# Node pass, token pass and experts of a graph block: the order of evictions, the residual carried in the token rows, ten routing batches, and unread products ahead of the first turned tile

### What does this kernel compute?

```python
xn = _layernorm(x)
x = x + gnn0(xn, W, ...) + mix0(xn)      # gnn0 needs xn @ W[r] for 8 relations r
x = x + ffn0(_layernorm(x))
xn = _layernorm(x)
x = x + gnn1(xn, ...) + mix1(xn)
tokens = _layernorm(x)
# moe(tokens): 8 experts, the best two of each token
logits = tokens @ router_w.T
rw, re = top_k(softmax(logits), 2)
rw = rw / max(rw.sum(-1), 1e-12)
combine = zeros((N, 8)); combine[arange(N)[:, None], re] = rw
out = tokens
for e in range(8):
    h = gelu(tokens @ w1[e] + b1[e], approximate=False)
    y = h @ w2[e] + b2[e]
    out = out + combine[:, e:e + 1] * y
return x + out
```

### What does the change do?

Node pass: ScalarE copies the next turned tile out between the third and the fourth bank of the tile before. Token pass: tokens plus input are no longer written; instead a row carries a scale and a shift by which the same sum is got back from the token. There are ten batches, on odd steps up to two scatters are issued, TensorE turns a tile before it takes the router's products of the one before, and fourteen products of 512 columns whose results nobody reads stand ahead of the first turned tile. Experts: in the first half ScalarE makes token plus input from the row, VectorE adds the weighted expert output to it, and the rows are written, not added, to the output. The second half adds as before.

```diff
 PAD_DST = 8191
 EPS = 1e-5
 NE = 8
-XW = C + 3
-BATCH = (8, 8, 8, 7, 6, 5, 4, 3)
+XW = C + 5
+BATCH = (4, 5, 6, 7, 7, 6, 5, 4, 3, 2)
 NBT = len(BATCH)
 BFIRST = tuple(sum(BATCH[:b]) for b in range(NBT))
 BMAX = max(BATCH)
...
         c_veps = ar.take(NT)
         c_rstd = ar.take(NT)
         c_shift = ar.take(NT)
-        c_both = ar.take(NT)
+        c_inv = ar.take(NT)
         posf = ar.take(BMAX * 2).rearrange("p (t k) -> p t k", k=2)
         pos = ar.take(NT * 2, I32).rearrange("p (t k) -> p t k", k=2)
         after_c = ar.at
...
                     first = (k * RH + NE * CAPT + j) * P
                     sp.dma_start(xs_d[first:first + P, :], zero_t).then_inc(sem(f"x4_zero{k}"), 16)
             for t in range(NT):
-                sp.wait_ge(*upto("c_x34", t + 1))
-                r = rows_of(t)
-                sp.dma_start(out[t * P:t * P + r, :], c_x34[t % 8][0:r, :]).then_inc(sem(f"s_out{t % 8}"), 16)
+                sp.wait_ge(*upto("c_x4", t + 1))
                 if t % 5 == 2 and t // 5 < NE:
                     sp.dma_start(w1_sb[:, t // 5, :, :], w1[t // 5, :, :].rearrange("(k p) n -> p k n", p=P)).then_inc(sem("w_moe_in"), 16)
                 if t % 5 == 4 and t // 5 < NE:
...
             def give(t):
                 if t in BFIRST:
-                    pool.wait_ge(*upto("r_pos", BFIRST.index(t) + 1))
+                    b_ = BFIRST.index(t)
+                    pool.wait_ge(*upto("c_back", 2 * (QUAD_OF[BFIRST[b_] + BATCH[b_] - 1] + 1)))
+                    pool.wait_ge(*upto("r_pos", b_ + 1))
                 scatter(t, 0)
             given, waiting = 0, []
...
                 for b_ in range(NBT):
                     if u == route_at(b_) + 4:
                         waiting += range(BFIRST[b_], BFIRST[b_] + BATCH[b_])
-                if waiting:
-                    give(waiting.pop(0))
-                    given += 1
+                for _ in range(1 + u % 2):
+                    if waiting:
+                        give(waiting.pop(0))
+                        given += 1
             for t in range(given, NT):
                 give(t)
+
+            def write_out(h):
+
+                pool.indirect_dma_start(
+                    out=out[:, :], out_offset=bass.IndirectOffsetOnAxis(ap=s_x[h].bitcast(I32)[:, C:C + 1], axis=0),
+                    in_=s_y[h % 4], in_offset=None, bounds_check=N - 1, oob_is_err=False).then_inc(sem(f"s_yout{h % 4}"), 16)
             def add_out(h):
...
             for t in range(SPB):
                 scatter(t, 1)
-            for j in range(8):
-                pool.wait_ge(*upto(f"s_out{j}", 16 * len(range(j, NT, 8))))
             for q in range(NSH):
                 pool.wait_ge(*upto("s_y", q + 1))
-                add_out(q % SPB)
+                write_out(q % SPB)
                 if q + SPB < NT:
                     scatter(q + SPB, 1)
             for j in range(4):
...
             if phase_end(act):
                 return
+            def evict(t_, s_, b_):
+                act.wait_ge(*upto(f"n0_y_mm{b_}", t_ + 1))
+                act.activation(ysb[s_][:, 512 * b_:512 * b_ + 512], bank[b_][:, :], ACT.Copy).then_inc(sem("n0_y_act"), 1)
+
+            def keep_turned(t_, s_, n_):
+                act.wait_ge(*upto("n0_t", t_ + 1))
+                if due(t_ - 1):
+                    act.wait_ge(*upto("n0_y_mm3", t_ - 1))
+                if due(16 * n_):
+                    act.wait_ge(*upto(f"n0_xnt_out{s_}", 16 * n_))
+                act.activation(xnt[s_], bank[4][:, 0:C], ACT.Copy).then_inc(sem("n0_xnt"), 1)
+                act.wait_ge(*upto("n0_xnt", t_ + 1))
+                alone(act)
+                act.dma_start(tile(xnt_d, t_), xnt[s_]).then_inc(sem(f"n0_xnt_out{s_}"), 16)
+
             for t, s, n in skewed(act):
-                if s[0] is not None:
-                    t_, s_, n_ = s
-                    if due(16 * n_):
-                        act.wait_ge(*upto(f"n0_y_out{s_}", 16 * n_))
-                    for b_ in range(4):
-                        act.wait_ge(*upto(f"n0_y_mm{b_}", t_ + 1))
-                        act.activation(ysb[s_][:, 512 * b_:512 * b_ + 512], bank[b_][:, :], ACT.Copy).then_inc(sem("n0_y_act"), 1)
+                if s[0] is None:
+                    keep_turned(*t)
+                    continue
+                t_, s_, n_ = s
+                if due(16 * n_):
+                    act.wait_ge(*upto(f"n0_y_out{s_}", 16 * n_))
+                for b_ in range(3):
+                    evict(t_, s_, b_)
                 if t[0] is not None:
-                    t_, s_, n_ = t
-                    act.wait_ge(*upto("n0_t", t_ + 1))
-                    if due(t_ - 1):
-                        act.wait_ge(*upto("n0_y_mm3", t_ - 1))
-                    if due(16 * n_):
-                        act.wait_ge(*upto(f"n0_xnt_out{s_}", 16 * n_))
-                    act.activation(xnt[s_], bank[4][:, 0:C], ACT.Copy).then_inc(sem("n0_xnt"), 1)
-                    act.wait_ge(*upto("n0_xnt", t_ + 1))
-                    alone(act)
-                    act.dma_start(tile(xnt_d, t_), xnt[s_]).then_inc(sem(f"n0_xnt_out{s_}"), 16)
+                    keep_turned(*t)
+                evict(t_, s_, 3)
             for s in range(2):
                 act.wait_ge(*upto(f"n0_xnt_out{s}", 16 * (NT // 2 + 1 - s)))
             if phase_end(act):
...
                 return
             for _, (ta, tb, tc), u in first_tiles():
                 if ta is not None:
-                    act.wait_ge(*upto("c_small", 2 * (QUAD_OF[ta] + 1)))
-                    if due(ta - 7):
-                        act.wait_ge(*upto(f"s_out{ta % 8}", 16 * (ta // 8)))
-                    act.activation(c_x34[ta % 8], acc[:, ta, :], ACT.Identity, scale=c_both[:, ta:ta + 1], bias=c_shift[:, ta:ta + 1]).then_inc(sem("c_x34"), 1)
-                    act.wait_ge(*upto("c_x34", ta + 1))
+                    act.wait_ge(*upto("c_small", QUAD_OF[ta] + 1))
                     act.activation(acc[:, ta, :], acc[:, ta, :], ACT.Identity, scale=c_rstd[:, ta:ta + 1], bias=c_shift[:, ta:ta + 1]).then_inc(sem("c_x4"), 1)
                 if tb is not None:
                     act.wait_ge(*upto("c_x4_t", tb + 1))
...
                     act.activation(s_w1[h % 4], own, ACT.Copy).then_inc(sem("s_w1"), 1)
                     if due(q):
                         activate(q - 1, (h + SPB - 1) % SPB, ex[h])
+                    if k == 0:
+                        act.wait_ge(*upto(f"s_in{h}", 16 * (i + 1)))
+                        if due(q - 3):
+                            act.wait_ge(*upto("s_y", q - 3))
+                        act.activation(s_u[h % 4], s_x[h][:, 0:C], ACT.Identity, scale=s_x[h][:, C + 3:C + 4], bias=s_x[h][:, C + 4:C + 5]).then_inc(sem("s_u"), 1)
             activate(NST - 1, SPB - 1, windows(act, NST + 1, 1, tile_exp, NE - 1)[0])
             phase_end(act)
...
                         sl = slice(QFIRST[q], QFIRST[q] + QUAD[q])
                         dve.wait_ge(*upto("c_rstd", q + 1))
                         dve.scalar_tensor_tensor(c_shift[:, sl], c_mv[:, sl, 0], -1.0, c_rstd[:, sl], ALU.mult, ALU.mult).then_inc(sem("c_small"), 1)
-                        dve.tensor_tensor(c_both[:, sl], c_rstd[:, sl], rdeg[:, sl], ALU.add).then_inc(sem("c_small"), 1)
+                        dve.tensor_tensor(acc_rows[:, sl, C + 4], c_mv[:, sl, 0], rdeg[:, sl], ALU.mult).then_inc(sem("c_back"), 1)
+                        chain(dve.reciprocal(c_inv[:, sl], c_rstd[:, sl]))
+                        chain(dve.tensor_tensor(c_inv[:, sl], c_inv[:, sl], rdeg[:, sl], ALU.mult))
+                        dve.tensor_scalar(acc_rows[:, sl, C + 3], c_inv[:, sl], 1.0, None, ALU.add).then_inc(sem("c_back"), 1)
                 if t is not None:
                     q = QUAD_OF[t]
                     dve.bn_stats(c_stats[t % 2], acc[:, t, :]).then_inc(sem("c_st"), 1)
...
                 dve.wait_ge(*upto("s_t", q + 1))
                 if due(q - 3):
                     dve.wait_ge(*upto(f"s_yout{h % 4}", 16 * ((q - h % 4) // 4)))
-                dve.tensor_scalar(s_y[h % 4], s_t[h % 4], s_x[h][:, C + 1 + k:C + 2 + k], None, ALU.mult).then_inc(sem("s_y"), 1)
+                if k == 0:
+                    dve.wait_ge(*upto("s_u", q + 1))
+                    dve.scalar_tensor_tensor(s_y[h % 4], s_t[h % 4], s_x[h][:, C + 1:C + 2], s_u[h % 4], ALU.mult, ALU.add).then_inc(sem("s_y"), 1)
+                else:
+                    dve.tensor_scalar(s_y[h % 4], s_t[h % 4], s_x[h][:, C + 2:C + 3], None, ALU.mult).then_inc(sem("s_y"), 1)
             dve.wait_ge(*upto("w_moe_in", 16 * (2 + 2 * NE)))
             dve.wait_ge(*upto("r_tiles", 3))
...
             if phase_end(pe):
                 return
+            w1_warm = rc3[:, 0:22, :].rearrange("p w r -> p (w r)")[:, 0:512]
+
             def ranks(b_):
                 pe.wait_ge(*upto("r_sel", b_ + 1))
...
```

(18 more changed lines are left out.)

### What does the profiler show before the change?

One profiled execution on the slowest core, in us unless ns is written; L12 is line 12 of the kernel. 1 busy time (PEld: TensorE's weight loads), 2 busy tenths in 40 slices (PEclk: granted clock), 3 DMA queues, 4 the chain that ended last, 5 costly groups with the idle time before them and its releaser, 6 DMA issues.

```text
span 5433.3 us, 94896 instructions
## 1 busy us (share of the span) xinstructions
PE 3995.7 (74%) x18384; PEld 2852.2 (52%) x18385; DVE 2561.7 (47%) x8043; ACT 1642.8 (30%) x3940; POOL 3376.6 (62%) x3577
## 2 busy tenths in 40 slices
PE   4999677777767777775989667677766666666678
PEld 2444456555655555554557445455544444444557
DVE  6888556666655566664874322222211111111535
ACT  0222122222200000000223444445444444444534
POOL 0000677777777777776101577777777777776577
PEclk8999888899899898887999898999888888887599
DMA  2333454555555555554214433333333333334566
GB/s 80 144 137 144 135 138 140 141 142 140 144 152 158 154 161 159 160 154 128 76 65 152 128 112 112 112 111 113 112 112 112 113 113 113 112 109 119 155 120 106
DMA packets 399085, 691.23 MB, mean 127 GB/s; under 512 B 96624, under 2 KB 275616, under 8 KB 392020
## 3 DMA queue, kind: packets, MB, share of 16 engines
q0 software_dynamic: 171360, 435.98, 29.2%
q10 hardware_dynamic: 135244, 125.67, 7.9%
q1 hardware_dynamic: 92392, 128.55, 7.6%
HBM read 559.36 MB, written 130.78 MB: 127 GB/s over the span
## 4 chain that ended last, share of the span: by engine, by line
POOL 47%; issue 25%; PE 19%; DMA 5%; DVE 2%; ACT 1%; SPq 1%; POOLq 1%; ACTq 0%; DVEq 0%
POOL arena L713 46%; PE bank L2093 7%; DMA arena<-y_table,arena 2%; PE bank L2260 2%; PE bank L2310 2%; PE bank L2251 2%; PE bank L2004 1%; PE bank L2449 1%; DMA out_x<-arena 1%; PE bank L2417 1%; PE bank L2458 1%; PE bank L2322 1%; POOL out_x L987 1%; PE bank L2072 0%; PE bank L2241 0%
## 5 line engine op out<-in xcount | busy, mean ns | idle before, releaser
L2110 PE MATMUL bank<-arena 128*128 x7040 | 2073.7, 448 | 1098.5 <-SPq L533 888.8
L2110 PEld LDWEIGHTS bank<-arena 128*128 128x128 f32 x7040 | 1496.7, 221 | 1554.5 <-issue 1328.9
L713 POOL DMA_INDIRECT arena<-y_table,arena x1564 | 1496.7, 957 | 495.5 <-issue 463.8
L713 POOL DMA_INDIRECT arena<-z_table,arena x1564 | 1483.7, 949 | 493.0 <-issue 472.0
L1485 DVE TENSOR_TENSOR acc<-acc,bank 128x256 f32 x880 | 367.0, 417 | 1229.1 <-PE bank L2110 1211.0
L1180 ACT ACTIVATE arena<-iota,dl_t 128x128 f32<-128x128 f32 x1768 | 558.6, 387 | 272.6 <-PE bank L2378 267.1
L1529 DVE TENSOR_SCALAR arena<-iota,dl_t,arena 128x128 f32<-128x128 f32 x1764 | 498.4, 358 | 61.2 <-DVE arena L1524 33.3
L1184 ACT ACTIVATE arena<-arena,ones 128x512 f32<-128x512 f32 x442 | 318.9, 721 | 313.8 <-PE bank L2110 275.9
L2093 PE MATMUL bank<-arena 128*128 128x512 f32 x784 | 383.7, 612 | 40.5 <-ACT arena L1033 40.5
L917 POOL TENSOR_TENSOR arena<-arena,mhalf 128x1 f32<-128x1 f32 x49 | 27.3, 557 | 497.6 <-DVE arena L1415 497.6
L1500 DVE TENSOR_SCALAR arena<-arena,node_at 128x512 bf16<-128x512 uint16 x443 | 167.4, 378 | 325.2 <-DMA arena<-dst_rows 312.8
(11 more groups left out here) (397 smaller groups left out, 4981.3 us busy)
## 6 DMA issues: line engine op xcount, KB each, us to landing
arena<-dst_rows ACTq DMA_DIRECT2D x444, 128.0 KB
y_table<-arena SPq DMA_DIRECT2D x49, 1024.0 KB, 4.3
arena<-xn_t ACTq DMA_DIRECT2D x196, 128.0 KB
arena<-y_table,arena POOLq DMA_INDIRECT x1564
arena<-z_table,arena POOLq DMA_INDIRECT x1564
arena<-xn_by_expert SPq DMA_DIRECT2D x112, 129.5 KB, 2.5
xn_t<-arena ACTq DMA_DIRECT2D x98, 128.0 KB, 3.3
slice_weights_t<-arena ACTq DMA_DIRECT2D x49, 256.0 KB, 2.0
```

Source lines behind the costliest of these rows:

```text
L713: pool.indirect_dma_start(out=ring[:, at_:at_ + C], out_offset=None, in_=table, in_offset=bass.IndirectOffsetOnAxis(ap=idx_s[:, k:k + 1], ...
L2110: last = mm(bank[h % 2][:, 0:C], lhs[:, j, :], rows_, start=j == 0, stop=j == GRP - 1)
```

### How fast was the old version?

| what | value |
|---|---|
| median of 3 runs | 5434.48 us (5433.63 to 5435.35) |
| the profiled execution's own time | 5435.07 us |
| its span in the profile | 5433.3 us |
| mean granted clock of TensorE | 0.888 of full speed |
| busy: PE, DVE, ACT, POOL | 3995.7, 2561.7, 1642.8, 3376.6 us |
| stretch 250 to 330 us (node pass): PE, DVE, POOL busy, clock | 73.49, 66.83, 7.20 of 80 us, 1.00 |
| stretch 5050 to 5100 us (token pass): PE, DVE, ACT, POOL busy, clock | 40.22, 31.15, 36.26, 31.02 of 50 us, 0.50 |
| stretch 5200 to 5250 us (first half of the experts): PE, POOL busy, clock | 37.82, 40.25 of 50 us, 0.97 |
| stretch 5350 to 5400 us (second half): PE, POOL busy, clock | 47.55, 36.69 of 50 us, 1.00 |

### Did it help?

The edit saved 1.0% of the run time.

The changed kernel takes 5378.4 us in the median (5377.04 to 5379.14), the kernel before 5434.06 us beside it: ratio 0.9898 with a 95% interval of 0.9882 to 0.9913, 55.7 us less. The profiled execution took 5379.14 us, its span is 5377.3 us.

A forecast was written before the change was run, and what follows sets the result against it. Each stage had its own limit: TensorE's wait, then VectorE, in the node pass; GpSimd in the changed token pass and the experts' first half. 5434 - 37 - 22 - 12 = 5363 us, range 5330 to 5398 us.

The forecast's parts named there:

- Node pass: Node pass: TensorE's 40.5 us idle for ScalarE's turned copy should go with an earlier copy, VectorE following closely; 37 us taken.
- Token pass: Token pass: swapping turning and router's products hides a 22.2 us copy wait, GpSimd then limits at 63 us; 22 us taken.
- Experts: Experts' first half: GpSimd sets the pace; a write issued like a scatter would give 23 us; half, 12 us, taken.
- The unread products: Start of token pass: the clock may rise after these products, but GpSimd then limits at 63 us; no separate size.
- The feared loss: Token pass and experts: paired scatters delay powers, 34 us; ScalarE's new operation adds 34 us; about 5465 us, slower chance 0.03.

### Why was the prediction near, and where its terms were off?

The forecast was 5363 us with a range of 5330 to 5398 us; the kernel took 5378.4 us against 5434.06 us before. The main cause of the 55.7 us is not one thing: the plain write in the experts' first half gives 24.5 us, the token pass 20.7 us, of which 15.8 us are TensorE's new order, and the node pass 10.9 us. Two terms of the sum were mis-sized: the gain of the node pass was put 26 us too high and that of the experts 12 us too low. That the sum came within 16 us is owed in part to luck, since these errors pull against each other.

- Node pass, said 37 us, got 10.9 us: this is the step that failed. It took the 40.5 us that TensorE stood idle for ScalarE's late copy of the turned tile as time that goes once the copy comes early. The copy did come early, 2.2 us ahead of its use in the tile read, but TensorE still stood 32.1 us, because at the same place it reads nine column numbers into registers. With these loads moved behind the first bank's products, the idle time fell to 1.8 us and the kernel took 5342.63 us against 5426.59 us before, 28.6 us less than the change alone at its ratio. That the 10.9 us come from the early copy is read from the timelines; no run put the late copy back alone. The sum had asked whether VectorE would become the limit, and not whether TensorE's own program held anything else between the two products. Ahead of the first product of a tile the gap was, in two tiles of four, 0.76 us with the late copy and still some 0.7 us without it: two waits ended almost together there, and the profile names only one. Of the other two, one kept a gap of about 1.15 us and one lost it; why the same loads cost so differently is not shown. The Trainium skill ("DMA: Bandwidth & Descriptors", Latency and other measured facts) gives a floor of some 600 ns for a `tensor_load`. If that is the register load here, the gaps of some 0.7 us are of that size; those of 1.15 us and of nothing are not.
- Token pass, said 22 us, got 20.7 us. That the wait for the turned copy goes when turning and the router's products change places was right: idle 22.2 us before, 0.0 us after; with the old order put back 19.4 us and a pass 15.8 us longer. That GpSimd would limit the pass then holds in part at most. In the chain of work that ended last, TensorE's turning and router products and ScalarE's copy had 60 per cent of the pass before (5005 to 5140 us); after the change (4994 to 5108 us) TensorE's two have 10 per cent and GpSimd's scatters and powers 22 per cent, with the rest in many small pieces. VectorE is busy 80 to 86 per cent of the stretches from 4994 to 5064 us, more than GpSimd in each of them. Whether GpSimd, VectorE or TensorE at the lower clock holds the pass was not tried.
- The unread products, said to change little because other engines limit: right. Without them the ratio is 0.9900 instead of 0.9898, although the granted clock in ten microseconds at the start of the pass is 0.67 instead of 0.98. Whether the other engines are the reason was not tried.
- Experts, said 12 us, got 24.5 us. The mechanism was named, and its size given as 23 us if a write is issued like a scatter; the sum took half of it for want of a row. A write takes 1.00 us on GpSimd, an add 1.55 to 1.58 us. With adds put back in the first half alone, that half went from 148.3 to 173.2 us, and the kernel was about 24.8 us slower. Over the 41 tiles in which GpSimd also issues a scatter, the shorter instruction comes to an estimated 24 us (0.58 us each). VectorE also waited less for its buffers, 7.7 us with the write and 25.0 us with the add; the two were not separated.
- The feared loss, two scatters holding up the powers and ScalarE's new operation holding up the experts, did not come: both stages are shorter.

### What carries over to other kernels?

When a profile names one wait in front of an instruction, look at the program of that engine for what else stands there, register loads above all: removing the named wait shows the next one, and the gain is the distance between the two, not the idle time. A register load placed behind products that are already issued was all but free in the changed kernel, but the same move made the kernel before slower by some 175 us, for a cause that stays open; so measure such a move in the very kernel that is to have it. If the first of several contributions to an output can be written instead of added, try it: here an indirect DMA on GpSimd's queue got shorter by a third, which counted in a stage where GpSimd set the pace.

### What was not expected of the hardware?

- An indirect DMA that adds kept GpSimd 1.55 to 1.58 us, the same DMA without the add 1.00 us.
- Moving nine register loads by two products changed the time by 28.6 us to the better in the changed kernel and by some 175 us to the worse in the kernel before, whose TensorE waited for the copy right ahead of them. There it stood 2.8 to 3.0 us behind the first bank's products in three tiles of four. A 1,024 KB store was under way each time, but also in the fourth tile, which has no such stand, so the cause stays open.
- From 5004 us on the granted clock stayed at 0.50 through the token pass of the changed kernel, in which TensorE was busy 71 to 84 per cent of each ten microseconds up to 5074 us.
